# Another order of loads, small operations and first products at the start of an eight-core memory-attention and FP4 feed-forward kernel

## The chip, the cores and the metric

The kernel runs on the eight NeuronCores of one Trainium2 chip. Cores 2b and 2b+1 take the two halves of sequence b of four; nothing is exchanged between cores, and every core runs the same program on its own rows. The time is that of the slowest core, in microseconds of device time. The kernel before takes 289.74 us (median of three runs, 289.35 to 291.02).

## The reference

For each of four sequences of 1,024 tokens with 256 features, the reference computes a memory attention and then a feed-forward layer:

- Each token is normalised by its root mean square: `x * rsqrt(mean(x*x) + 1e-6)`, times a gain `store_norm_g` (in the attention's stored part) or `retrieve_norm_g` (in its queries).
- Keys and values are `ss @ w_kv`, for 8 heads of 128. A two-layer memory `silu(k @ w0) @ w1` is differentiated against the values, chunk by chunk of 64 tokens, with a learned step size per token and head. The gradients are scanned over the 16 chunks with two learned gates (momentum and decay), which gives each chunk its own updated `w0` and `w1`.
- Queries go through the updated memory, are normalised, gated, combined by `w_combine`, and added to the tokens. A layer norm follows.
- A feed-forward layer with FP4-quantised activations and weights (`silu(gate) * up`, then down), added to its input, and a second layer norm.

## The kernel before

**Tiles.** A core holds a window of 1,088 tokens as nine tiles of up to 128 tokens (128 on the partitions): tiles 0 to 3 come before its own rows, tiles 4 to 7 are its own, tile 8 has 64 rows for shifted queries. The 8 heads are worked on in two groups of four, so that one step is one tile and one group, a 128x512 operand. Steps 0 to 7 (`N0` = 8) handle tiles 0 to 3, the other eight handle the core's own tiles; after that comes the feed-forward layer.

**Order.** There is no scheduler: each engine's program is written out by hand, each engine runs its instructions strictly in the written order, and engines meet at counted semaphores. SyncE issues all loads, one after the other, in one queue.

**The start.** This is the stretch that the diff touches. The names in it:

- `keys_raw`, `values_raw`: 128x2x512 pieces of `w_kv` for a group of heads, the two halves `k` = 0, 1 being the two halves of the 256 features. They lie in memory that the tile `W` uses later, so the trace calls them `W` (for the second group also `x`). DVE scales them by the gain `sg` and splits them into a high and a low part: `keys_high` and `keys_low` (L794, L800, out `wkv_high`, `wkv_low`), `values_high` and `values_low` (L804, L810).
- `xw`, the window of tokens, lies in memory named `wgu` in the trace. ScalarE sums the squares of a tile's rows (`token_squares`, L504), GpSimd adds eps and raises to the power -0.5 (`token_scale`, L380 and L382), DVE multiplies (`normalise`, L791), TensorE transposes (`tokens_to_columns`, L1229) and ScalarE copies to `yT` (`columns`, L512). The nine tiles go in groups 0, 1 to 3, and 4 to 8 (`XGROUPS`); the numbers 0, 1 and 2 of these groups are the arguments.
- `cur_high`, `cur_low`: the transposed tile of the current step, as two parts. Step 0's are made by ScalarE (L517) and DVE (`first_columns_low`, L821), later ones by GpSimd (`load_cur`, L400, L402).
- `turned_keys` (PE L1234, ACT L521) transposes the raw keys; `hidden_weights` (PE L1241, ACT L526, DVE L816, out `wkm_high`, `wkm_low`) multiplies them with `w0`, so that the memory's first layer `h1` is one product with the tokens. `keys`, `h1` and `values` are all `project`, six products of 128x512 at L1279.
- `keep_clock` (L1434): transposes of the identity matrix into an unused bank, which compute nothing that is used.
- `logits` (L1248): a tile's logits for gates and step sizes; they need `wl`, eight small products on GpSimd (L390) of the small weights `wsm`. DVE copies them out (`chunk_logits_out`, L825), TensorE sums them by chunk (L1266), ScalarE takes tanh (L545 for step sizes, L551 for gates), and DVE turns them into step sizes (`step_scale`, L829).
- `output_gradient` (L894, out `dp`): the difference between prediction and values times the step size, step by step. `dp(0)` is its first instance; `weigh_chunks` (L833 to L864) comes right behind it on DVE.

## Time and profile before

The profiled execution took 290.05 us. Its span, from the first to the last instruction of the slowest core, is 288.3 us, so 1.75 us lie outside the span.

| engine | busy us | share of span |
|---|---|---|
| PE (TensorE matmul) | 273.1 | 95% |
| PEld (weight load) | 237.9 | 83% |
| DVE (VectorE) | 231.2 | 80% |
| ACT (ScalarE) | 127.4 | 44% |
| POOL (GpSimd) | 107.8 | 37% |

The chain of work that ended last lies on PE for 69% of the span and on DVE for 19%; 5% is issue, 3% ACT, 2% DMA. The loads fill about the first 42 us. A busy PE is not a useful PE: `keep_clock` counts as busy.

How the rows are to be read: a timeline row has the start in us, the duration in us, the engine, the line in the kernel before, the operation, what it writes and reads, and how many alike follow one another; in brackets stands how long the engine had been idle and what it waited for. The end of a row is modelled for a matmul, so the start of the next row says better when PE was done.

### The profile page before, as it was taken

How to read it: one execution, taken by the hardware profiler on the slowest of the kernel's cores; microseconds unless marked ns; L12 is line 12 of the kernel's file. 1: busy time of each engine (PE TensorE's matmuls, PEld its weight loads, DVE VectorE, ACT ScalarE, POOL GpSimd, SP SyncE). 2: the span in 40 equal slices, each digit the busy share in tenths (PEclk: the TensorE clock that was granted, in tenths of full speed). 3: DMA queues.
4: the chain of work that ended last, by engine and by line, in shares of the span. 5: the costliest groups of instructions: out<-in, count | busy, mean ns of one | idle time of the engine just before them, and what ended most of it. 6: DMA issues, size and time to landing. Idle time of an engine off the chain costs nothing.

```text
span 288.3 us, 5439 instructions; the slowest of 8 cores (286.1 to 288.3 us)
## 1 busy us (share of the span) xinstructions
PE 273.1 (95%) x2035; PEld 237.9 (83%) x2035; DVE 231.2 (80%) x518; ACT 127.4 (44%) x322; POOL 107.8 (37%) x135
## 2 busy tenths in 40 slices
PE   5999989999999999989999999999999999997993
PEld 5897969999989899877989889998889896774662
DVE  0648998797768784798979989798965979899985
ACT  2575454854582450625253342616334242525430
POOL 3182765155145020133534526174341526320112
PEclk9999999999999999999999999999999999999999
DMA  6899420000000000000000000000000000000002
GB/s 150 180 297 271 169 72 1 2 0 2 0 0 2 0 1 2 1 2 0 2 0 2 1 2 0 2 0 2 1 2 0 2 2 0 0 5 0 0 0 73
DMA packets 8249, 9.03 MB, mean 31 GB/s; under 512 B 1888, under 2 KB 6688, under 8 KB 8224
## 3 DMA queue, kind: packets, MB, share of 16 engines
q1 hardware_dynamic: 8224, 8.69, 10.8%
q8 instruction: 16, 0.26, 0.4%
q14 instruction: 9, 0.07, 0.1%
HBM read 8.17 MB, written 0.52 MB: 30 GB/s over the span
## 4 chain that ended last, share of the span: by engine, by line
PE 69%; DVE 19%; issue 5%; ACT 3%; DMA 2%; POOL 1%; POOLq 0%; SPq 0%; DVEq 0%; ACTq 0%
PE bank L1279 18%; PE bank L1342 9%; PE bank L1306 5%; PE bank L1363 5%; PE bank L1410 5%; PE bank L1318 4%; PE bank L1312 4%; PE bank L1375 4%; PE bank L1426 3%; PE bank L1398 3%; PE bank L1384 3%; PE bank L1355 2%; DMA W<-L_attn_w_kv 2%; DVE U L1038 1%; PE bank L1241 1%
## 5 line engine op out<-in xcount | busy, mean ns | idle before, releaser
L434 POOL TENSOR_TENSOR W<-U,w 128x512 f32<-128x512 f32 x32 | 41.3, 1290 | 29.6 <-DVE U L1038 29.5
L1038 DVE SCALAR_TENSOR_TENSOR U<-U,gates,mom 128x256 f32<-128x256 f32 x64 | 31.4, 531 | 0.0
L1025 DVE SCALAR_TENSOR_TENSOR mom<-mom,gates,bank 128x256 f32<-128x256 f32 x64 | 27.6, 472 | 1.2 <-PE bank L1410 1.2
L1279 PE MATMUL bank<-wkv_high,cur_high 128*128 128x512 f32 x64 | 28.0, 437 | 0.5 <-DVE cur_low L821 0.4
L416 POOL TENSOR_TENSOR vrs<-vss,neghalf 128x4 f32<-128x4 f32 x8 | 8.3, 1042 | 45.3 <-DVE vss L913 45.3
L1279 PE MATMUL bank<-wkv_low,cur_high 128*128 128x512 f32 x64 | 25.3, 395 | 0.0
L1279 PE MATMUL bank<-wkv_high,cur_low 128*128 128x512 f32 x64 | 25.3, 395 | 0.0
L1426 PE MATMUL bank<-wgu,raw_gate 128*128 128x320 f32 (+1 forms) x64 | 20.7, 464 | 0.6 <-ACT raw_gate L601 0.6
L400 POOL CAST cur_high<-yT 128x256 fp32r<-128x256 f32 x11 | 5.9, 541 | 40.4 <-PE bank L1279 28.3
L1312 PE MATMUL bank<-w,turned 128*128 128x128 f32 x128 | 17.3, 278 | 0.0
L1318 PE MATMUL bank<-w1T,turned 128*128 128x128 f32 x128 | 17.3, 278 | 0.0
L1312 PEld LDWEIGHTS bank<-w,turned 128*128 128x128 f32 x128 | 16.1, 191 | 1.1 <-ACT turned L651 0.3
L1426 PEld LDWEIGHTS bank<-wgu,raw_gate 128*128 128x128 f32 x64 | 11.5, 190 | 6.0 <-ACT raw_gate L601 0.8
L606 ACT ACTIVATE qT<-bank 128x512 f32<-128x512 f32 x8 | 4.8, 599 | 26.2 <-PE bank L1363 26.2
L1363 PE MATMUL bank<-yT,wq 128*128 128x128 f32 x128 | 16.3, 280 | 0.0
L1058 DVE SCALAR_TENSOR_TENSOR dh<-dsl,bank 128x512 f32<-128x512 f32 x12 | 8.2, 685 | 10.1 <-PE bank L1318 10.1
L1318 PEld LDWEIGHTS bank<-w1T,turned 128*128 128x128 f32 x128 | 15.7, 192 | 0.1
L1363 PEld LDWEIGHTS bank<-yT,wq 128*128 128x128 f32 x128 | 14.9, 192 | 0.8
L1375 PEld LDWEIGHTS bank<-qT,W 128*128 128x128 f32 x128 | 15.1, 192 | 0.3 <-issue 0.2
L1375 PE MATMUL bank<-qT,W 128*128 128x64 f32 x128 | 15.3, 271 | 0.0
L894 DVE TENSOR_TENSOR dp<-bank,lrg 128x512 f32<-128x512 f32 x16 | 11.0, 686 | 5.3 <-PE bank L1312 5.3
L586 ACT ACTIVATE W<-bank,half_weight 128x128 f32<-128x128 f32 x48 | 13.1, 383 | 4.8 <-PE bank L1279 4.8
(200 smaller groups left out, 721.4 us busy)
## 6 DMA issues: line engine op xcount, KB each, us to landing
W<-L_attn_w_kv SPq DMA_DIRECT2D x2, 512.0 KB, 8.6
mom<-L_attn_w_combine SPq DMA_DIRECT2D x1, 1024.0 KB, 13.2
wq<-L_attn_w_q SPq DMA_DIRECT2D x1, 1024.0 KB, 14.4
raw_down<-L_ffn_w_down SPq DMA_DIRECT2D x1, 704.0 KB, 10.5
raw_gate<-L_ffn_w_gate SPq DMA_DIRECT2D x1, 640.0 KB, 8.9
raw_up<-L_ffn_w_up SPq DMA_DIRECT2D x1, 640.0 KB, 8.4
W<-L_attn_w_kv SPq DMA_DIRECT2D x2, 256.0 KB, 4.2
wgu<-window SPq DMA_DIRECT2D x1, 512.0 KB, 7.6
```

The lines of the kernel that those rows point to most:

```text
L434: nc.gpsimd.tensor_tensor(W_v[:, h:h + 2, c, :], u, w01[:, None, :].broadcast_to([P, 2, 2 * DH]), ALU.add).then_inc(pool_W, 1)
L1025: nc.vector.scalar_tensor_tensor(out=mom_v[:, h, :], in0=mom_v[:, h, :], scalar=gates_v[:, h, chunk:chunk + 1], in1=dW_bank[pair][c][:, e ...
L1038: nc.vector.scalar_tensor_tensor(out=u_new, in0=u_old, scalar=gates_v[:, H + h, chunk:chunk + 1], in1=mom_v[:, h, :], op0=ALU.mult, op1=AL ...
L1279: ins = mm(dst[:, :], cur_v[load % 2][x][:, k, :], w[y][:, k, c0:c0 + GW], start=(k == 0 and j == 0), stop=(stop and k == KD - 1 and j == ...
L1306: ins = tr(b_T[:, h * DH:(h + 1) * DH], src[:, h * DH:(h + 1) * DH], ident[:, :])
L1312: ins = mm(b_pred[:, hs], turned[:, hs], w01[:, DH:2 * DH], start=False, stop=(h == HPG - 1))
L1318: ins = mm(b_mix[:, hs], turned[:, hs], w1T[:, :], start=True, stop=True)
L1342: ins = mm(sum_bank[s][pair][:, (2 * e + layer) * DH:(2 * e + layer + 1) * DH], left[:, s, hs], right[:, hs], start=(i == 0 and layer == 0 ...
L1363: ins = mm(b_mix[:, h * DH:(h + 1) * DH], wq_v[:, k, c0:c0 + DH], yT_v[:, k, col:col + P], start=(k == 0), stop=(k == KD - 1))
L1375: ins = mm(b_x[:, q], W_v[:, hg * HPG + h, c, 0:DH], qT[hg][:, q], start=True, stop=True)
L1410: ins = mm(dW_bank[pair][c][:, (2 * e + layer) * DH:(2 * e + layer + 1) * DH], left[r, hs], right[r, hs], start=True, stop=True)
L1426: ins = mm(dst[:, 0:c1 - c0], xT[j][:, k, :], wgu[:, k, part * I_FF + c0:part * I_FF + c1], start=(k == 0), stop=(k == KD - 1))
```

## The change

The diff moves work in the first 25 us on all five queues and removes one kind of instruction. Its lines from 316 on are shifted in the new file.

- SyncE: tile 0 of the window is loaded first, then half 0 of the keys, the gain, half 1. The first group's value weights come ahead of the five small loads.
- Eps: `xw` gets a 257th column per tile, filled once with `(RMS_EPS * D) ** 0.5`; the sum of squares with scale 1/16 then holds eps already, and the three additions on GpSimd go.
- TensorE: 22 clock transposes ahead of the first tile's transposes, then the raw keys and `keys(0)`, which waits for each half of `wkv_low` in turn, then `hidden_weights`, tiles 1 to 3, and `h1(0)`; `keys(1)` and the transposes of `a1` come ahead of `values(0)`.
- ScalarE, GpSimd, DVE: their orders follow.

On DVE the start of the program read before as follows (`wkv` with `sg` are keys, with `minus_sg` values; `wgu` is a tile's normalisation):

```order
L794 TENSOR_SCALAR wkv_high<-W,sg 128x512 x2
L800 SCALAR_TENSOR_TENSOR wkv_low<-W,sg,wkv_high 128x512 x2
L791 TENSOR_SCALAR wgu<-wgu,rstd 128x256
L821 TENSOR_TENSOR cur_low<-bank,cur_high 128x256
L816 SCALAR_TENSOR_TENSOR wkm_low<-bank,sg,wkm_high 128x512 x2
L804 TENSOR_SCALAR wkv_high<-W,minus_sg 128x512 x2
L791 TENSOR_SCALAR wgu<-wgu,rstd 128x256 x3
```

And now, in the new file's lines:

```order
L796 TENSOR_SCALAR wkv_high<-W,sg 128x512
L793 TENSOR_SCALAR wgu<-wgu,rstd 128x256
L796 TENSOR_SCALAR wkv_high<-W,sg 128x512
L802 SCALAR_TENSOR_TENSOR wkv_low<-W,sg,wkv_high 128x512
L823 TENSOR_TENSOR cur_low<-bank,cur_high 128x256
L802 SCALAR_TENSOR_TENSOR wkv_low<-W,sg,wkv_high 128x512
L793 TENSOR_SCALAR wgu<-wgu,rstd 128x256 x3
L818 SCALAR_TENSOR_TENSOR wkm_low<-bank,sg,wkm_high 128x512 x2
```

The first tile's normalisation moved between the two halves of the keys, and that of tiles 1 to 3 moved ahead of `wkm_low` and of both value parts.

A little further on in DVE's program, up to `dp(0)` (`U` is the copied logits, `lrg` the step sizes), there stood before:

```order
L810 SCALAR_TENSOR_TENSOR wkv_low<-W,minus_sg,wkv_high 128x512 x2
L839 SCALAR_TENSOR_TENSOR dsl<-a_0,th 128x512
L825 COPY U<-bank 128x64
L791 TENSOR_SCALAR wgu<-wgu,rstd 128x256 x4
L791 TENSOR_SCALAR wgu<-wgu,rstd 64x256
L829 TENSOR_SCALAR lrg<-lrg 128x4x8
L894 TENSOR_TENSOR dp<-bank,lrg 128x512
```

And now:

```order
L812 SCALAR_TENSOR_TENSOR wkv_low<-W,minus_sg,wkv_high 128x512 x2
L841 SCALAR_TENSOR_TENSOR dsl<-a_0,th 128x512
L827 COPY U<-bank 128x64
L831 TENSOR_SCALAR lrg<-lrg 128x4x8
L793 TENSOR_SCALAR wgu<-wgu,rstd 128x256 x4
L793 TENSOR_SCALAR wgu<-wgu,rstd 64x256
L897 TENSOR_TENSOR dp<-bank,lrg 128x512
```

The step sizes moved ahead of the normalisation of tiles 4 to 8.

On PE, behind the end of `h1(0)` (its last product reads `cur_low`), stood before the clock transposes and those of tiles 1 to 3, and then `values(0)`:

```order
L1279 MATMUL bank<-wkm_high,cur_low 128x512
L1434 MATMUL bank<-ident 128x128 x8
L1229 MATMUL bank<-ident,wgu 128x128 x6
L1434 MATMUL bank<-ident 128x128 x6
L1279 MATMUL bank<-wkv_high,cur_high 128x512
```

Now they stand behind `hidden_weights` and ahead of `h1(0)`:

```order
L1244 MATMUL bank<-w,U 128x128 x8
L1439 MATMUL bank<-ident 128x128 x4
L1232 MATMUL bank<-ident,wgu 128x128 x6
L1439 MATMUL bank<-ident 128x128 x4
L1284 MATMUL bank<-wkm_high,cur_high 128x512
```

Of 14 clock transposes behind `h1(0)` none is left there; eight stand ahead of it, and `keys(1)` and the four transposes of `a1` follow it.

The diff, cut to its core:

```diff
@@ -165,9 +165,10 @@
...
-        xw = wgu_all[:, 0:XT * D].rearrange("p (t d) -> p t d", t=XT)
+        xw_eps = wgu_all[:, 0:XT * (D + 1)].rearrange("p (t d) -> p t d", t=XT)
+        xw = xw_eps[:, :, 0:D]
         SQUARES = 4
-        squares = wd_all[:, 0:SQUARES * D].rearrange("p (t d) -> p t d", t=SQUARES)
+        squares = wd_all[:, 0:SQUARES * (D + 1)].rearrange("p (t d) -> p t d", t=SQUARES)
...
@@ -323,16 +324,17 @@
                 sp.dma_start(values_raw[hg],
                              in_rows[:, :, DI + hg * GW:DI + (hg + 1) * GW]).then_inc(v_in[hg], 16)
-            for k in range(KD):
+            window_in(0, 0, 1)
+            sp.dma_start(keys_raw[0][:, 0, :], in_rows[:, 0, 0:GW]).then_inc(k_in[0], 16)
+            sp.dma_start(sg[:, :], store_g).then_inc(sg_in, 16)
+            for k in range(1, KD):
                 sp.dma_start(keys_raw[0][:, k, :], in_rows[:, k, 0:GW]).then_inc(k_in[k], 16)
-            sp.dma_start(sg[:, :], store_g).then_inc(sg_in, 16)
-            window_in(0, 0, 1)
             sp.dma_start(w01[:, 0:DH], mem_w0).then_inc(w0_in, 16)
             window_in(1, 1, PRE)
+            values_in(0)
             sp.dma_start(rg[:, :], retrieve_g).then_inc(small_in, 16)
             for j, w in enumerate((w_mom, w_decay, w_step, w_gate)):
                 sp.dma_start(wsm_v[:, :, j, :], w.rearrange("(k p) h -> p k h", p=P)).then_inc(small_in, 16)
-            values_in(0)
             sp.dma_start(w01[:, DH:2 * DH], mem_w1).then_inc(w1_in, 16)
             window_in(2, PRE, T)
             sp.dma_start(xw[0:YB - S, T, :], window[S:YB, :]).then_inc(x_in[2], 16)
...
@@ -363,32 +365,23 @@
             nc.gpsimd.affine_select(out=ident[:, :], in_=ident[:, :], compare_op=ALU.not_equal, fill=1.0, base=0,
                                     pattern=[[-1, P]], channel_multiplier=1).then_inc(ident_set, 1)
             pool.wait_ge(ident_set, 1)
-            consts = ((neghalf[:, :], -0.5), (ssq[:, T:XT], 1.0), (ones, 1.0), (raw_gate[LASTM:P, (MT - 1) * D:MT * D], 0.0),
+            consts = ((neghalf[:, :], -0.5), (xw_eps[:, :, D:D + 1], (RMS_EPS * D) ** 0.5), (ssq[:, T:XT], 1.0), (ones, 1.0), (raw_gate[LASTM:P, (MT - 1) * D:MT * D], 0.0),
...
+            def token_scale(g):
+
+                t0, t1 = XGROUPS[g]
+                pool.wait_ge(sq_done, t1)
+                nc.gpsimd.tensor_tensor(rstd[:, t0:t1], ssq[:, t0:t1], neghalf[:, t0:t1], ALU.pow).then_inc(rstd_done, 1)
+
+            token_scale(0)
             pool.wait_ge(sg_in, 16)
             nc.gpsimd.tensor_scalar(minus_sg[:, :], sg[:, :], -1.0, None, ALU.mult).then_inc(sg_set, 1)
-
-            def token_scale(g):
-
-                t0, t1 = XGROUPS[g]
-                pool.wait_ge(sq_done, t1)
-                nc.gpsimd.tensor_scalar(ssq[:, t0:t1], ssq[:, t0:t1], RMS_EPS, None, ALU.add).then_inc(eps_added, 1)
-                pool.wait_ge(eps_added, g + 1)
-                nc.gpsimd.tensor_tensor(rstd[:, t0:t1], ssq[:, t0:t1], neghalf[:, t0:t1], ALU.pow).then_inc(rstd_done, 1)
-
-            token_scale(0)
             token_scale(1)
-
-            pool.wait_ge(small_in, 16 * 5)
-            for kind, gain, sign in ((0, sg, 1.0), (1, sg, -1.0), (2, sg, 1.0), (3, rg, 1.0)):
-                for k in range(KD):
-                    nc.gpsimd.tensor_scalar(wl_v[:, k, kind, :], wsm_v[:, k, kind, :], gain[:, k:k + 1], sign,
-                                            ALU.mult, ALU.mult).then_inc(wl_set, 1)
             def load_cur(load):
@@ -435,6 +428,11 @@
                                             w01[:, None, :].broadcast_to([P, 2, 2 * DH]), ALU.add).then_inc(pool_W, 1)
             load_cur(1)
+            pool.wait_ge(small_in, 16 * 5)
+            for kind, gain, sign in ((0, sg, 1.0), (1, sg, -1.0), (2, sg, 1.0), (3, rg, 1.0)):
+                for k in range(KD):
+                    nc.gpsimd.tensor_scalar(wl_v[:, k, kind, :], wsm_v[:, k, kind, :], gain[:, k:k + 1], sign,
+                                            ALU.mult, ALU.mult).then_inc(wl_set, 1)
             token_scale(2)
             for n in range(N0):
                 if n + 2 <= N0:
...
@@ -501,7 +499,7 @@
                     rows = tile_rows(t)
                     if t >= SQUARES:
                         act.wait_ge(sq_done, t - SQUARES + 1)
-                    nc.scalar.activation(squares[0:rows, t % SQUARES, :], xw[0:rows, t, :], ACT.Square, scale=D ** -0.5,
+                    nc.scalar.activation(squares[0:rows, t % SQUARES, :], xw_eps[0:rows, t, :], ACT.Square, scale=D ** -0.5,
                                          accum_out=ssq[0:rows, t:t + 1]).then_inc(sq_done, 1)
             def columns(t0, t1):
@@ -526,17 +524,13 @@
                 nc.scalar.activation(wkm_v[0][:, k, hg * GW:(hg + 1) * GW], prep_bank[hg][k][:, :], ACT.Copy,
                                      scale=sg[:, k:k + 1]).then_inc(wkm_high, 1)
-            turned_keys(0, 0)
-            turned_keys(0, 1)
             token_squares(0)
-            act.wait_ge(sg_in, 16)
-            hidden_weights(0, 0)
             first_columns()
-            hidden_weights(0, 1)
-            token_squares(1)
-
+            for k in range(KD):
+                turned_keys(0, k)
             act.wait_ge(cur_low, 1)
             columns(*XGROUPS[0])
+            token_squares(1)
             def rates_before():
@@ -639,24 +633,32 @@
                 for h in range(h0, h1):
                     nc.scalar.activation(wc_v[0][:, h, :], comb_v[:, h, :], ACT.Copy, scale=gam[:, h:h + 1]).then_inc(wc_high, 1)
+            def hidden_columns(n):
+                act.wait_ge(pe_a1T, n + 1)
+                nc.scalar.activation(turned[:, :], b_T[:, :], ACT.Copy).then_inc(act_a1T, 1)
+
+            keys(0)
+            act.wait_ge(sg_in, 16)
+            for k in range(KD):
+                hidden_weights(0, k)
+            columns(*XGROUPS[1])
             silu(0)
-            keys(0)
             one_more(0)
-            columns(*XGROUPS[1])
             token_squares(2)
+            hidden_columns(0)
             rates_before()
             turned_w1()
+            gates_before()
             for n in range(N0):
-                act.wait_ge(pe_a1T, n + 1)
-                nc.scalar.activation(turned[:, :], b_T[:, :], ACT.Copy).then_inc(act_a1T, 1)
-                if n == 0:
-                    gates_before()
-                    columns(*XGROUPS[2])
+                if n > 0:
+                    hidden_columns(n)
                 if n == N0 - 1:
                     square_weights(n - 1)
                 if n + 1 == EARLY:
                     act.wait_ge(weights_set, 6)
                 keys(n + 1)
+                if n == 0:
+                    columns(*XGROUPS[2])
                 silu(n + 1)
                 if n == 0:
                     for k in range(KD):
@@ -865,28 +867,29 @@
 
             dve.wait_ge(sg_in, 16)
-            for k in range(KD):
-                dve.wait_ge(k_in[k], 16)
-                keys_high(0, k)
-            for k in range(KD):
-                keys_low(0, k)
+            dve.wait_ge(k_in[0], 16)
+            keys_high(0, 0)
             normalise(0, *XGROUPS[0])
+            dve.wait_ge(k_in[1], 16)
+            keys_high(0, 1)
+            keys_low(0, 0)
             first_columns_low()
+            keys_low(0, 1)
+            normalise(1, *XGROUPS[1])
             for k in range(KD):
                 hidden_weights_low(0, k)
             dve.wait_ge(sg_set, 1)
             dve.wait_ge(v_in[0], 16)
             for k in range(KD):
                 values_high(0, k)
-            normalise(1, *XGROUPS[1])
             for k in range(KD):
                 values_low(0, k)
             slope_part(0)
             dve.wait_ge(logits_pe, 1)
             chunk_logits_out(0, PRE)
-            normalise(2, *XGROUPS[2])
             dve.wait_ge(lr_act, 1)
             step_scale(0, PRE)
+            normalise(2, *XGROUPS[2])
             def output_gradient(n):
                 i, hg = tile_of(n), group_of(n)
@@ -1268,13 +1271,15 @@
             SPLIT = ((0, 0), (0, 1), (1, 0))
-            def project(dst, n, w, c0, stop=True):
+            def project(dst, n, w, c0, stop=True, made=None):
                 load = n if n < N0 else N0 + (n - N0) // HG
                 if load == 0:
                     pe.wait_ge(cur_low, 1)
                 else:
                     pe.wait_ge(pool_cur, 2 * load)
                 for k in range(KD):
+                    if made is not None:
+                        pe.wait_ge(made, k + 1)
                     for j, (x, y) in enumerate(SPLIT):
                         ins = mm(dst[:, :], cur_v[load % 2][x][:, k, :], w[y][:, k, c0:c0 + GW], start=(k == 0 and j == 0),
                                  stop=(stop and k == KD - 1 and j == len(SPLIT) - 1))
@@ -1290,9 +1295,9 @@
                 project(b_h1, n, wkm_v, group_of(n) * GW).then_inc(pe_h1, 1)
             def keys(n):
-                if n in (0, PRE):
-                    pe.wait_ge(k_low, KD * (group_of(n) + 1))
-                project(b_mix, n, wkv_v, group_of(n) * GW).then_inc(pe_k, 1)
+                if n == PRE:
+                    pe.wait_ge(k_low, KD * HG)
+                project(b_mix, n, wkv_v, group_of(n) * GW, made=k_low if n == 0 else None).then_inc(pe_k, 1)
             def values(n):
                 if n in (0, PRE):
@@ -1434,23 +1439,23 @@
                     tr(region, ident[:, :], ident[:, :])
             unused = b_logits[:, 0:P]
-            keep_clock(unused, 12)
+            keep_clock(unused, 22)
+            tokens_to_columns(*XGROUPS[0])
             for k in range(KD):
                 pe.wait_ge(k_in[k], 16)
                 turned_keys(0, k)
-            keep_clock(unused, 4)
+            keys(0)
             pe.wait_ge(w0_in, 16)
             for k in range(KD):
                 hidden_weights(0, k)
-            tokens_to_columns(*XGROUPS[0])
-            keep_clock(unused, 6)
-            keys(0)
+            keep_clock(unused, 4)
+            tokens_to_columns(*XGROUPS[1])
+            keep_clock(unused, 4)
             h1(0)
-            keep_clock(unused, 8)
-
-            pe.wait_ge(yT_set, 1)
-            tokens_to_columns(*XGROUPS[1])
-            keep_clock(unused, 6)
+            pe.wait_ge(act_k, 1)
+            keys(1)
+            pe.wait_ge(act_a1, 1)
+            transpose_heads(a1[0]).then_inc(pe_a1T, 1)
             values(0)
             pe.wait_ge(wl_set, KINDS * KD)
             for t in range(PRE):
@@ -1461,13 +1466,11 @@
             pe.wait_ge(yT_set, PRE)
             tr(b_w1T, w01[:, DH:2 * DH], ident[:, :]).then_inc(w1T_pe, 1)
             for n in range(N0):
-                pe.wait_ge(act_a1, n + 1)
-                transpose_heads(a1[n % 2]).then_inc(pe_a1T, 1)
                 if n >= 1:
+                    pe.wait_ge(act_a1, n + 1)
+                    transpose_heads(a1[n % 2]).then_inc(pe_a1T, 1)
                     pe.wait_ge(dve_dh1, n)
-                else:
-                    pe.wait_ge(act_k, 1)
-                keys(n + 1)
+                    keys(n + 1)
                 if n == 0:
                     pe.wait_ge(const_set, CONSTS)
                     pe.wait_ge(logits_out, 1)
```

## Rows read from the trace of the kernel before

**Rows 1.** Spans of two of the eight cores: us from first to last instruction, granted clock.

```profile
core 1: 286.1 us, clock 1.000
core 7: 288.3 us, clock 0.998
```

**Rows 2.** Timeline of DVE, core 7, the first 25 us.

```profile
6.78 0.88 DVE L794 TENSOR_SCALAR wkv_high<-W,sg 128x512 fp32r<-128x512 f32 x2 [6.78 <-DMA sg<-L_attn_store_norm_g]
7.57 1.41 DVE L800 SCALAR_TENSOR_TENSOR wkv_low<-W,sg,wkv_high 128x512 fp32r<-128x512 f32 x2
...
12.42 1.40 DVE L816 SCALAR_TENSOR_TENSOR wkm_low<-bank,sg,wkm_high 128x512 fp32r<-128x512 f32 x2
...
15.38 0.93 DVE L791 TENSOR_SCALAR wgu<-wgu,rstd 128x256 f32<-128x256 f32 x3 [0.78 <-POOL rstd L382]
...
21.11 0.22 DVE L825 COPY U<-bank 128x64 f32<-128x64 f32 x1 [2.54 <-PE bank L1248]
22.25 2.07 DVE L791 TENSOR_SCALAR wgu<-wgu,rstd 128x256 f32<-128x256 f32 x5 [0.91 <-POOL rstd L382]
...
24.63 0.69 DVE L894 TENSOR_TENSOR dp<-bank,lrg 128x512 f32<-128x512 f32 x1 [0.22 <-PE bank L1312]
```

**Rows 3.** Timeline of DVE, core 1: its `dp(0)`.

```profile
22.33 0.69 DVE L894 TENSOR_TENSOR dp<-bank,lrg 128x512 f32<-128x512 f32 x1 [0.43 <-PE bank L1312]
```

**Rows 4.** Chain that ended last, core 7: start, us, what.

```profile
1.15 5.40 DMA W<-L_attn_w_kv
...
24.63 0.10 DVE dp L894
```

**Rows 5.** Stretches of core 7: us, busy PE, PEld, DVE, ACT, POOL (counts), clock, DMA.

```profile
24.63:42.17 17.54, 16.45 (x117) 14.28 (x115) 16.71 (x46) 10.40 (x25) 9.56 (x9) 1.00 0.51 168
```

**Rows 6.** Timeline of PE, core 7.

```profile
6.60 1.11 PE L1234 MATMUL bank<-ident,W 128*128 128x128 f32 x4 [1.40 <-DMA W<-L_attn_w_kv]
...
8.36 3.04 PE L1241 MATMUL bank<-w,U 128*128 128x128 f32 x16
...
14.12 0.40 PE L1279 MATMUL bank<-wkm_high,cur_high 128*128 128x512 f32 x1
...
15.53 1.03 PE L1434 MATMUL bank<-ident 128*128 128x128 f32 x8
...
17.72 0.50 PE L1279 MATMUL bank<-wkv_high,cur_high 128*128 128x512 f32 x1
...
20.92 0.31 PE L1462 MATMUL bank<-ident,w 128*128 128x128 f32 x1
```

**Rows 7.** Timeline of SyncE, core 7: when loads were issued.

```profile
0.72 0.85 SPq L327 DMA_DIRECT2D W<-L_attn_w_kv  x2
...
2.09 0.43 SPq L318 DMA_DIRECT2D wgu<-window  x1
...
3.03 0.43 SPq L318 DMA_DIRECT2D wgu<-window  x1
```

**Rows 8.** Loads of core 7: KB each, median us from issue to landing.

```profile
wgu<-window SPq DMA_DIRECT2D x1, 384.0 KB, 5.4
wgu<-window SPq DMA_DIRECT2D x1, 128.0 KB, 4.9
```

**Rows 9.** The two loads of keys (L327) on core 7.

```profile
DMA to landing us min/median/max: 2.9/4.2/5.4
```

**Rows 10.** Timeline of ACT, core 7.

```profile
12.51 0.41 ACT L504 ACTIVATE wd<-wgu 128x256 f32<-128x256 f32 x1
...
21.43 0.20 ACT L545 ACTIVATE lrg<-bank 128x32 f32<-128x32 f32 x1 [0.83 <-DVE U L825]
```

**Rows 11.** Timeline of POOL, core 7.

```profile
13.90 0.40 POOL L380 TENSOR_SCALAR ssq<-ssq 128x3 f32<-128x3 f32 x1 [4.16 <-ACT wd L504]
14.38 0.97 POOL L382 TENSOR_TENSOR rstd<-ssq,neghalf 128x3 f32<-128x3 f32 x1
```

**Rows 12.** Timeline of PE, core 0: the same 16 products.

```profile
7.42 2.05 PE L1241 MATMUL bank<-w,U 128*128 128x128 f32 x16 [0.82 <-DMA w<-L_attn_mem_w]
```

8 lines of the change are left out of this document (4 added, 4 removed).

## The prediction

> **What bounds the kernel now.** I read the spans of the cores first, then the timelines of the engines over the first 25 us, core by core, then the chain of waits, then the loads. Core 7 is the slowest with 288.3 us, core 1 is among the fastest with 286.1 [rows 1]. The reader should look for the first place at which they differ by those 2.2 us. It is `dp(0)` on DVE: 24.63 on core 7 [rows 2] and 22.33 on core 1 [rows 3]. Taken from the spans this leaves 263.67 and 263.77 us, so everything behind `dp(0)` takes the same time wherever that starts, and the time is the latest `dp(0)` of all cores + 263.7 + the 1.75 us outside the span. The chain of waits says why: from 24.63 on it runs on DVE [rows 4], which is busy for 16.71 of the 17.54 us up to the end of `dp(1)` [rows 5]. So the question is when `dp(0)` starts on the slowest core, and that is the start-up.
>
> The start-up of core 7 waits first for its keys: the chain's first long piece is the second half of the keys, which lands at 1.15 + 5.40 = 6.55 [rows 4], and PE stands idle 1.40 us for it [rows 6]. After that PE is the thread: `hidden_weights` 3.04 us, `h1(0)` at 14.12, 2.19 us of clock transposes and of those of tiles 1 to 3 (15.53 to 17.72), `values(0)` and logits to 20.92 [rows 6]. Then DVE copies the logits at 21.11, waits for GpSimd until 22.25, normalises five tiles and reaches `dp(0)` [rows 2].
>
> **The change on the slowest core, step by step.**
>
> *Loads.* Before, four loads stand first: 256 KB, 256 KB, 1 KB and tile 0 with 128 KB; the last of them was issued at 2.09 and landed 4.9 later, at 7.0 [rows 7, 8]. The change issues the same four in another order, the second keys half last. I take 7.0 for it. Bounds: 6.55 (no later than before) and 2.09 + 5.4 = 7.5 (its own old delay from its new issue). Tile 0, now issued at 0.72, lands at about 0.72 + 2.9 = 3.6, the delay of the quicker key load [rows 7, 9]. Its squares, its scale and, behind the gain and `keys_high` of half 0 (0.44, half of 0.88 [rows 2]), its normalisation are over by about 6; the gain lay at 6.78 before behind both halves [rows 2] and now follows one, so it lands between 3.6 and 6.78, and only above 6.2 would it cost anything.
>
> *DVE and ACT up to the squares of tiles 1 to 3.* DVE waits for the second half at 7.0, with its whole program queued behind that wait. Then `keys_high` 0.44 and `keys_low` of half 0, 0.70 (half of 1.41 [rows 2]): 8.15. `cur_low` has no row here; a tile's normalisation takes 0.31 and a 512-wide part 0.70 [rows 2]; I take 0.45: 8.6. ACT copies the tile to `yT` (0.20 for 32 columns, 0.41 for a square of the same 256 [rows 10]; I take 0.4), and the squares start at 9.0, against 12.51 before [rows 10]. The second window load lies there at 3.03 + 5.4 = 8.4 [rows 7, 8].
>
> *From the squares to `h1(0)`.* Before, 2.87 us passed from the squares at 12.51 to the normalisation at 15.38 [rows 2, 10]. The added eps took 0.48 of it, from 13.90 to 14.38 [rows 11], so 2.39 are left: 11.4. The normalisation is 0.93, then, in DVE's new order behind it, `wkm_low` 1.40 [rows 2]: 13.7, and `h1(0)` starts at 13.75. Here most of the 3.5 us is given away: before, `h1(0)` did not wait for the normalisation and started at 14.12 [rows 6]. The gain is 0.37. Meanwhile PE does `keys(0)` (1.41, as `h1` from 14.12 to 15.53 [rows 6]) from 8.65 and `hidden_weights` in 2.05 [rows 12], to 12.1; ACT's `wkm_high` is ready at about 12.8, and the second `wkm_low` starts at 13.0. That cover is 0.2 us.
>
> *From `h1(0)` to the logits.* Before 20.92 - 14.12 = 6.80. Now `h1(0)` 1.41, `keys(1)` 1.41, four transposes of `a1`, `values(0)` and the logits. The 20 transposes in 2.19 us give 0.11 each, so 0.44; values and logits are 20.92 - 17.72 = 3.20 [rows 6]. Sum 6.46, and the logits end at 20.2. The 2.19 us leave this place, but `keys(1)` and `a1` came to it.
>
> *From the logits to `dp(0)`.* Copy 0.19 later, tanh 0.32 behind that and 0.20 long [rows 2, 6, 10], step sizes at most as long as the copy, 0.2, then five tiles in 2.07 [rows 2]: 20.2 + 0.19 + 0.32 + 0.20 + 0.2 + 2.07, about 23.1. DVE's old wait for GpSimd until 22.25 goes: the five squares now follow `one_more` on ACT at about 16.8, and their scale is ready near 20.2, 0.8 us ahead of its use.
>
> *What I cost at nothing.* The 257th column is one element in a square and one fill of nine elements on GpSimd, hidden behind tile 0's landing; uncovered it costs less than the 0.48 of an eps addition. Ten more clock transposes at the start cost at most 10 x 0.19 (3.04 over 16 [rows 6]) and PE has nothing else until tile 0 is normalised. `keys(0)` now waits between its halves for the second `wkv_low`, ready at 8.6 + 0.70, when its first half ends: 0 to 0.1, with `hidden_weights` queued behind. The value weights come earlier, the small weights later, by one 512 KB load; their products on GpSimd are wanted at 18.5 and by my chain done at 17.7. If that cover goes, each us costs a us.
>
> The sum is 24.63 - 23.1 = 1.5 us. From the profiled 290.05 that gives 288.55; the median of the runs shown is 0.31 lower, 289.74, so I forecast 288.2, with 287.6 to 288.6 of its own (gain 1.1 to 2.1).
>
> **The rivals.**
>
> *Loads land later.* The chain hangs on the second keys half until the squares, one us for one. At 7.5 the gain is 1.0; if the value weights right behind crowd the queue for another half us, 0.5. Time 288.7 to 289.2. For it speaks that its issue moves from 1.15 to 2.09; against it that the bytes ahead are the same.
>
> *Loads as on other cores.* If the keys come as on core 1, the second window load at 8.4 sets the squares: 0.55 earlier, gain 2.1 or a little more, 287.6 to 287.2. Against it speaks that all cores must then be early.
> Tile rows now start every 1,028 bytes in SBUF instead of every 1,024; all of this trace's window loads have the old pitch, and the 384 KB landed 1.4 us behind the 128 KB (8.4 and 7.0 [rows 7, 8]). The Trainium skill, in "DMA: Bandwidth & Descriptors", section "How a descriptor splits into AXI transactions", says that a descriptor is cut into 256-byte transactions and that one which doesn't start at a multiple of 256 bytes needs one more. If that holds for the written side, a 1 KB row takes five for four, a quarter of 1.4 us, an estimate of 0.35; no row here shows it. By that rule this rival would give 287.6 to 288.0, while my forecast would stay, since the squares wait until 9.0 and not 8.4.
>
> *Nothing is won.* PE, not DVE, could bound the stretch behind `dp(0)`, as it is busy for 16.45 of 17.54 us [rows 5]. Against it: DVE's busy 16.71 is more, and PE's products before `dp(0)` end earlier still. Time 289.7.
>
> *Slower: PE at its lower rate.* On core 7 the 16 products of `hidden_weights` take 3.04 us after PE had stood idle, on core 0 2.05 [rows 6, 12]; the granted clock says 0.998 over the span [rows 1], so the row's duration has to tell the level. The change leaves PE with ten transposes of work (1.1 us) between the clock transposes and 8.65. If it is, or falls, at 1.2 GHz there, `hidden_weights` costs 1.0 more, the 12 products of `keys(0)` and `h1(0)` (2.82 at the higher level) up to 2.8 more: 1.0 to 3.8 lost. I take 3.2, nearer to the halved rate. It decides from 1.5 lost; at 3.2 the time is 289.74 + 1.7 = 291.4. Against it: the 22 transposes run without a break, and on core 0 the idle 0.82 us ahead of the row [rows 12] did no harm.
>
> **How the numbers follow.** Forecast 0.46, later loads 0.24, earlier loads 0.16, nothing won 0.05, lower rate 0.09. A measurement of this kernel can tell 0.5%, that is 1.45 us, from no change: 288.29 is the border. Some two thirds of the forecast's own range lie below it, 0.30; with the earlier loads the chance of faster is 0.46. Slower is nearly all of the lower rate, 0.08; the rest is 0.46. The range that holds the time 8 times in 10 goes from 287.0 (earlier loads, with half a us to spare for handoffs I sized long) to 289.6 (later loads at their worst, with some rate lost).
>
> **What would show it.** On core 7 the squares of tiles 1 to 3 near 9.0, `h1(0)` near 13.75, the logits' end near 20.2 and `dp(0)` near 23.1; and span minus `dp(0)` at 263.7 on every core. `hidden_weights` near 2.05 on cores that had 3.04. I am wrong if another core is the latest for a reason not named, if `h1(0)` starts below 13 or above 15, or if the stretch behind `dp(0)` changes length.

## The result and the profile after

The changed kernel is slower, by about 0.6%. Its six undisturbed runs take 291.24 to 292.80 us, nine of the kernel before, on the same chip, 289.35 to 291.51: a ratio of 1.0059 [1.0037, 1.0081]. (Three more runs, in which cores of a die ran at a granted clock of about 0.90, took 309 to 310 us and are left out.) The forecast was 288.2 us, its range ended at 289.6.

The profiled execution took 292.80 us. Spans of four of its cores (us, mean granted clock), which answer to [rows 1]:

```profile
core 0: 285.9 us, clock 0.998
core 1: 291.0 us, clock 0.984
core 4: 290.3 us, clock 0.984
core 7: 286.9 us, clock 0.990
```

Core 7, on which the forecast was worked out, did become 1.4 us faster. Cores 1 and 4 became 4.9 and 3.6 us slower. DVE of core 7, lines that answer to [rows 2]:

```profile
5.35 0.49 DVE L796 TENSOR_SCALAR wkv_high<-W,sg 128x512 fp32r<-128x512 f32 x1 [5.35 <-DMA sg<-L_attn_store_norm_g]
...
11.86 0.88 DVE L793 TENSOR_SCALAR wgu<-wgu,rstd 128x256 f32<-128x256 f32 x3 [3.54 <-POOL rstd L379]
12.66 1.40 DVE L818 SCALAR_TENSOR_TENSOR wkm_low<-bank,sg,wkm_high 128x512 fp32r<-128x512 f32 x2
...
20.76 0.23 DVE L827 COPY U<-bank 128x64 f32<-128x64 f32 x1 [2.46 <-PE bank L1251]
21.31 0.75 DVE L831 TENSOR_SCALAR lrg<-lrg 128x32 f32<-128x32 f32 x1 [0.33 <-ACT lrg L539]
21.98 1.39 DVE L793 TENSOR_SCALAR wgu<-wgu,rstd 128x256 f32<-128x256 f32 x5
23.52 0.69 DVE L897 TENSOR_TENSOR dp<-bank,lrg 128x512 f32<-128x512 f32 x1 [0.15 <-PE bank L1317]
```

DVE of core 1, where [rows 3] showed `dp(0)` at 22.33 before:

```profile
8.63 0.49 DVE L796 TENSOR_SCALAR wkv_high<-W,sg 128x512 fp32r<-128x512 f32 x1 [8.63 <-DMA sg<-L_attn_store_norm_g]
9.03 0.35 DVE L793 TENSOR_SCALAR wgu<-wgu,rstd 128x256 f32<-128x256 f32 x1
...
27.37 0.68 DVE L897 TENSOR_TENSOR dp<-bank,lrg 128x512 f32<-128x512 f32 x1
```

The first wait is the reading that matters: the gain lands at 8.63, and tile 0, in SBUF since 2.8, is normalised behind it. The chain of waits of core 1 (start, us, what) begins there too, where [rows 4] began with the keys:

```profile
1.62 6.98 DMA sg<-L_attn_store_norm_g
10.12 1.71 PE bank L1237 x8
11.83 2.56 PE bank L1284 x6
14.39 2.26 PE bank L1244 x16
```

The loads of the two cores, KB and us from issue to landing, first core 1, then core 0 (the keys' row is the mean of two):

```profile
W<-L_attn_w_kv SPq DMA_DIRECT2D x2, 256.0 KB, 6.9
wgu<-window SPq DMA_DIRECT2D x1, 128.0 KB, 2.1
sg<-L_attn_store_norm_g SPq DMA_DIRECT2D x1, 1.0 KB, 7.0
```

```profile
W<-L_attn_w_kv SPq DMA_DIRECT2D x2, 256.0 KB, 3.8
wgu<-window SPq DMA_DIRECT2D x1, 128.0 KB, 2.0
sg<-L_attn_store_norm_g SPq DMA_DIRECT2D x1, 1.0 KB, 3.0
```

Tile 0 takes 2.0 to 2.2 us on every core, where [rows 8] had 4.9. The gain behind it takes 7.0 us on core 1 and 6.2 on core 4, but 2.9 to 3.7 on the other six. What PE makes of it, core 1:

```profile
1.51 4.31 PE L1439 MATMUL bank<-ident 128*128 128x128 f32 x22 [1.51 <-POOL ident L365]
9.43 0.69 PE L1232 MATMUL bank<-ident,wgu 128*128 128x128 f32 x2 [3.61 <-DVE wgu L793]
...
11.48 0.78 PE L1284 MATMUL bank<-wkv_high,cur_high 128*128 128x512 f32 x1
...
14.19 2.46 PE L1244 MATMUL bank<-w,U 128*128 128x128 f32 x16
16.48 0.60 PE L1439 MATMUL bank<-ident 128*128 128x128 f32 x4
```

And core 0:

```profile
7.97 0.50 PE L1284 MATMUL bank<-wkv_high,cur_high 128*128 128x512 f32 x1 [0.86 <-DVE cur_low L823]
...
9.48 1.95 PE L1244 MATMUL bank<-w,U 128*128 128x128 f32 x16
11.27 0.60 PE L1439 MATMUL bank<-ident 128*128 128x128 f32 x4
```

By these starts core 1 is 3.51 us late at `keys(0)`, `keys(0)` then takes 2.71 us instead of 1.51, and `hidden_weights` 2.29 instead of 1.79. That is 3.51 + 1.20 + 0.50 = 5.21, and from there to `dp(0)` (27.37 against 22.16) nothing is added. The stretches of core 1 (us, busy time by engine, granted clock, DMA share, GB/s) show what the 1.70 are:

```profile
5.80:9.40 3.60, 0.02 (x1) 0.00 (x0) 0.77 (x3) 0.00 (x0) 0.52 (x1) 0.87 0.83 242
9.40:11.40 2.00, 1.97 (x9) 1.97 (x10) 1.86 (x4) 0.77 (x2) 0.00 (x0) 0.50 0.71 163
11.40:14.20 2.80, 2.80 (x9) 2.22 (x9) 0.26 (x1) 2.27 (x9) 0.19 (x1) 0.50 0.65 199
...
16.50:18.00 1.50, 1.50 (x16) 1.44 (x14) 1.34 (x2) 1.35 (x5) 0.21 (x1) 1.00 0.92 275
```

The first 17 transposes of core 1 start 0.21 us apart and the last five 0.11: PE begins at the lower rate and reaches the higher one at 5.0. Then it idled 3.61 us, the granted clock fell to 0.50 (1.2 of 2.4 GHz), and it was back at 1.00 by 16.5. The Trainium skill, "TensorE: Matmul & The Clock Gate", section "Part 1: The HAM clock gate", says that the throttled state is the default and that activity releases it; the trace agrees.

Which cores come late changes from run to run. The spans of all cores over the undisturbed runs (48 spans of the changed kernel, 184 of the kernel before beside e1 to e4) tell the whole result: the median core takes 287.0 us after and 286.9 before. The median slowest core takes 289.7 after and 288.2 before. Spans above 288.5 are 29% after, 4% before. The typical core won nothing, and the tail grew.

### The profile page after: what moved, and what is told of

The parts are those of the page before. It is cut to its first block, busy times and chain, and to the rows that moved or that the text cites. A ratio compares the mean times of both kernels' runs of the same rounds, so it can differ in the third digit from the quotient of the medians.

```text
span 291.0 us, 5424 instructions; the slowest of 8 cores (285.9 to 291.0 us)
## 1 busy us (share of the span) xinstructions
PE 273.3 (94%) x2029; PEld 238.0 (82%) x2029; DVE 231.6 (80%) x518; ACT 127.9 (44%) x322; POOL 107.3 (37%) x133
## 4 chain that ended last, share of the span: by engine, by line
PE 68%; DVE 20%; issue 5%; ACT 3%; DMA 2%; POOL 1%; SPq 0%; POOLq 0%; DVEq 0%; ACTq 0%
PE bank L1284 18%; PE bank L1347 9%; PE bank L1311 5%; PE bank L1368 5%; PE bank L1415 5%; PE bank L1323 4%; PE bank L1380 4%; PE bank L1317 4%; PE bank L1431 3%; PE bank L1403 3%; PE bank L1389 3%; DMA sg<-L_attn_store_norm_g 2%; PE bank L1360 2%; DVE U L1041 1%; DVE x L950 1%
```

## The experiments

"Late gain" is the latest landing of the gain on any core of the profiled execution, in us; the spans are taken over all undisturbed runs. e1 to e4, e5 to e8 and e9 to e12 ran on three chips, and each ratio is to the kernel before on the same chip; the row of the kernel before has its spans beside e1 to e4. Beside e5 to e8 they were 287.1 and 288.0, beside e9 to e12 287.2 and 288.5.

| kernel | ratio to before [95%] | median core, median slowest core, us | late gain | latest `dp(0)` |
|---|---|---|---|---|
| before | 1 | 286.9, 288.2 | 6.78 | 24.63 |
| changed | 1.0059 [1.0037, 1.0081] | 287.0, 289.7 | 8.63 | 27.37 |
| e1 before, new loads | 1.0071 [1.0054, 1.0088] | 289.2, 290.0 | 8.91 | 26.97 |
| e2 changed, old loads | 1.0066 [1.0046, 1.0086] | 287.4, 290.1 | 6.74 | 26.95 |
| e3 value weights back | 1.0039 [1.0027, 1.0051] | 286.8, 289.2 | 7.88 | 25.49 |
| e4 44 clock transposes | 1.0014 [0.9995, 1.0032] | 287.9, 288.8 | 8.09 | 25.03 |
| e5 tile 0 second | 1.0014 [0.9994, 1.0035] | 286.8, 288.3 | 6.59 | 25.11 |
| e6 tile normalised first | 0.9970 [0.9949, 0.9991] | 286.8, 287.3 | 7.86 | 24.12 |
| e7 before, eps column | 0.9990 [0.9974, 1.0007] | 287.0, 287.9 | 5.72 | 24.42 |
| e8 tile on ACT's queue | 1.0100 [1.0075, 1.0125] | 289.4, 290.6 | 6.65 | 28.07 |
| e9 gain behind keys | 0.9979 [0.9961, 0.9997] | 287.1, 288.2 | 7.80 | 23.96 |
| e10 e6, values forward | 0.9972 [0.9953, 0.9991] | 287.1, 288.0 | 8.19 | 24.36 |
| e11 e6, no filler | 1.0025 [1.0006, 1.0043] | 287.5, 289.4 | 7.58 | 26.02 |
| e12 hidden weights first | 0.9961 [0.9943, 0.9980] | 286.9, 287.4 | 8.27 | 25.34 |

**First question: the loads, the engines' order, or PE's clock.** The first theory was that the new order of loads makes the loss by itself. Its rival was that the engines' new order does, by leaving PE nothing to do until the tile is normalised.

e1: the kernel before with the new order of loads alone.

```diff
-            for k in range(KD):
-                sp.dma_start(keys_raw[0][:, k, :], ...)
-            sp.dma_start(sg[:, :], store_g)
             window_in(0, 0, 1)
+            sp.dma_start(keys_raw[0][:, 0, :], ...)
+            sp.dma_start(sg[:, :], store_g)
+            for k in range(1, KD):
+                sp.dma_start(keys_raw[0][:, k, :], ...)
```

> Every engine as in the kernel before; only SyncE issues the loads in the new order. Theory A (the new order of loads makes the keys and the gain land about 3 us late on two or three cores, whatever the engines do): cores with the gain landing at 7.5 or later again, their dp(0) at 26 or later, time 291 to 293. Theory B (loads are late on a few cores in either order, and the new order of the engines makes more of it: everything stands behind the gain, PE idles and falls to its lower clock): time 289.5 to 290.5, as before, and the value weights no longer make PE wait on any core.

The median core loses about 2.2 us. The old programs want both keys halves first, and the second now lands at 6.7 to 7.4 on six cores; cores 0 and 7 have the gain only at 8.00 and 8.91. PE waits for that half and works at the lower rate for longer: on six cores the rate rises only at 8.97 to 12.25, in the kernel before on two (10.27 and 10.65).

e2: the changed kernel with the old order of loads (e1's lines the other way round).

> Every engine as in the changed kernel; only SyncE issues the loads in the old order. Theory A: the late landings shrink to the old ones (second keys half at most 6.6, gain at most 6.8), latest dp(0) 23 to 24, time 288.0 to 289.3. Theory B: as the changed kernel, 291 to 292.7, with PE idle over 3 us on some core and keys(0) at half the rate there.

No gain is later than 6.74, and the loss is the same. Tile 0, now fourth in the queue, is normalised at 7.2 to 8.2, and PE idles 1.2 to 3.0 us for it. PE of core 6, the latest:

```profile
8.52 0.69 PE L1231 MATMUL bank<-ident,wgu 128*128 128x128 f32 x2 [2.99 <-DVE wgu L792]
...
10.57 0.78 PE L1283 MATMUL bank<-wkv_high,cur_high 128*128 128x512 f32 x1
11.14 0.63 PE L1283 MATMUL bank<-wkv_low,cur_high 128*128 128x512 f32 x1
```

From the second on the products follow one another at 0.43 us, the lower rate. So each half of the change is slower alone, and neither theory holds alone. What the two have in common, on their latest cores, is a wait of PE of 2 us and more (4.41 us on core 7 of e1, 2.99 on core 6 of e2) and products at half rate behind it.

e3: the changed kernel with the value weights behind the small loads again.

```diff
-            values_in(0)
             sp.dma_start(rg[:, :], retrieve_g)
             ...
+            values_in(0)
```

> The changed kernel, but the first group's value weights are issued behind the five small loads, as before; tile 0 stays the first load. Under theory A this tells which part of the order does it: if the value weights crowd the queue, late landings go and the time is 288 to 289.3; if it is tile 0 ahead of the keys, the time stays at 291 to 292.7. Theory B: 291 to 292.7.

Cores are late here as well (gain at 6.95 to 7.88 on four); the interval meets that of the changed kernel. e10 below settles this part.

e4: the changed kernel with 44 clock transposes at the start.

```diff
-            keep_clock(unused, 22)
+            keep_clock(unused, 44)
```

> The changed kernel with 44 clock transposes at the start of PE instead of 22, so that PE works to about 8. It takes away the lower clock and leaves the late loads. If the lower clock is some 2.4 us of a late core's loss (keys(0) 2.7 instead of 1.4, hidden_weights 2.3 instead of 1.8, ten transposes 1.4 instead of 1.1 less): late cores at 288.6 to 289, undisturbed cores up to 1 us later than 286.5, time 288.6 to 290. If the loads alone make the loss: 291 or more.

Loads are late on three cores again. On core 6 the gain lands at 8.09, yet `keys(0)` takes 1.50 and `dp(0)` is at 24.77, where core 4 of the changed kernel, with the gain at 7.86, had 26.67. The price is that PE reaches tile 0 only at 7.75 to 9.22: the median core loses 0.9 us, while the slowest gains as much. On a late core the lower rate is thus worth about 2 us, more than half of the 3.6 us that core 4 lost. The time, 290.63 in the median, stayed above the 288.6 to 290 expected.

**Second question: can the late loads be taken out of the way?** The theory now: tile 0 lies in SBUF at 2.8, but DVE normalises it behind its wait for the gain, so on a core with late loads PE goes idle and its clock falls. The rival: late keys alone make the late cores late.

e5: tile 0 second, behind half 0 of the keys.

```diff
-            window_in(0, 0, 1)
             sp.dma_start(keys_raw[0][:, 0, :], in_rows[:, 0, 0:GW]).then_inc(k_in[0], 16)
+            window_in(0, 0, 1)
```

> The changed kernel with half 0 of the keys issued first and tile 0 second. If tile 0 at the head of the queue is what pushes the keys and the gain back on two or three cores, the gain lands by 6.8 on all eight cores, as before, no dp(0) is later than 25, and the ratio to the kernel before is 1.000 to 1.003. If some cores' first loads are late whatever stands first and the engines' new order only exposes it, the gain still lands at 8 or later on one to three cores and the ratio stays at 1.004 or above.

The gain is at 6.59 or earlier on all cores; one `dp(0)` misses the bound of 25, with 25.11 on core 3, where the clock falls to 0.50 behind an idle stretch of 1.65 us. With tile 0 first on SyncE's queue, the latest gain is at 7.58 to 8.91 in each of the nine profiled runs (changed, e1, e3, e4, e6, e9 to e12). With half 0 of the keys first, it is at 5.72 to 6.78 (before, e2, e5, e7).

e6: e3, and tile 0 normalised ahead of the wait for the gain, with clock transposes on both sides of its transposes.

```diff
+            normalise(0, *XGROUPS[0])
             dve.wait_ge(sg_in, 16)
             ...
             keys_high(0, 0)
-            normalise(0, *XGROUPS[0])
+            first_columns_low()
             ...
             keys_low(0, 0)
-            first_columns_low()
...
-            keep_clock(unused, 22)
+            keep_clock(unused, 14)
             tokens_to_columns(*XGROUPS[0])
+            keep_clock(unused, 14)
```

> The changed kernel with the value weights behind the small loads again, tile 0 normalised on DVE ahead of its wait for the gain, and 14 clock transposes on either side of the tile's transposes in place of 22 ahead of them. If the loss is that everything on DVE and so on PE stands behind the gain, and PE then loses its clock, tile 0 is normalised by 4.5 on every core, PE's longest idle stretch up to keys(0) is under 1.5 us, the latest dp(0) is 24.7 or earlier and the ratio is 0.996 to 1.001. If late keys alone set the late cores, dp(0) is at 25.5 or later on some core and the ratio is 1.003 or above.

This version beats both kernels: 289.03 to 289.23 us in its eleven undisturbed runs, against a median of 289.84 of the kernel before beside it (the changed kernel, measured against it in other runs, stands at 1.0059). Tile 0's normalisation starts at 4.83 to 4.85 on every core, a little later than the 4.5 expected; PE's longest idle stretch up to `keys(0)` is 0.82 us. Its loads are late too. DVE and PE of core 3:

```profile
4.83 0.35 DVE L793 TENSOR_SCALAR wgu<-wgu,rstd 128x256 f32<-128x256 f32 x1 [4.83 <-POOL rstd L379]
7.86 0.48 DVE L796 TENSOR_SCALAR wkv_high<-W,sg 128x512 fp32r<-128x512 f32 x1 [2.68 <-DMA sg<-L_attn_store_norm_g]
...
24.12 0.69 DVE L897 TENSOR_TENSOR dp<-bank,lrg 128x512 f32<-128x512 f32 x1
```

```profile
1.52 3.25 PE L1439 MATMUL bank<-ident 128*128 128x128 f32 x14 [1.52 <-POOL ident L365]
...
5.64 1.69 PE L1439 MATMUL bank<-ident 128*128 128x128 f32 x14
7.70 1.38 PE L1237 MATMUL bank<-ident,W 128*128 128x128 f32 x8 [0.38 <-DMA W<-L_attn_w_kv]
9.88 0.47 PE L1284 MATMUL bank<-wkv_high,cur_high 128*128 128x512 f32 x1 [0.80 <-DVE wkv_low L802]
10.19 0.39 PE L1284 MATMUL bank<-wkv_low,cur_high 128*128 128x512 f32 x1
...
11.35 1.95 PE L1244 MATMUL bank<-w,U 128*128 128x128 f32 x16
```

The gain lands at 7.86 as on core 4 of the changed kernel; `dp(0)` is at 24.12 and not at 26.67.

e11: e6 without the 14 transposes behind the tile, to tell order and clock apart.

```diff
             tokens_to_columns(*XGROUPS[0])
-            keep_clock(unused, 14)
```

> The run with tile 0 normalised first, without the 14 clock transposes behind the tile's transposes, so that PE idles from about 5.9 to the keys. If PE's granted clock is what late loads cost, PE idles 1 to 2.5 us there, late cores show 0.5 to 0.9 granted behind it and dp(0) at 25 or later, and the ratio is 1.003 to 1.007. If the order on DVE was the whole gain, the ratio stays within 0.002 of 0.997.

Core 3 is again a late one, with the gain 0.28 us earlier than above, and so a pair with it. DVE, then PE, then one stretch:

```profile
7.58 0.49 DVE L796 TENSOR_SCALAR wkv_high<-W,sg 128x512 fp32r<-128x512 f32 x1 [2.39 <-DMA sg<-L_attn_store_norm_g]
...
26.02 0.69 DVE L897 TENSOR_TENSOR dp<-bank,lrg 128x512 f32<-128x512 f32 x1 [0.22 <-PE bank L1317]
```

```profile
1.52 3.25 PE L1439 MATMUL bank<-ident 128*128 128x128 f32 x14 [1.52 <-POOL ident L365]
5.24 0.69 PE L1232 MATMUL bank<-ident,wgu 128*128 128x128 f32 x2 [0.48 <-DVE wgu L793]
7.41 1.97 PE L1237 MATMUL bank<-ident,W 128*128 128x128 f32 x8 [1.48 <-DMA W<-L_attn_w_kv]
9.60 0.77 PE L1284 MATMUL bank<-wkv_high,cur_high 128*128 128x512 f32 x1 [0.22 <-DVE wkv_low L802]
10.16 0.63 PE L1284 MATMUL bank<-wkv_low,cur_high 128*128 128x512 f32 x1
...
12.29 2.70 PE L1244 MATMUL bank<-w,U 128*128 128x128 f32 x16
```

```profile
9.50:11.40 1.90, 1.80 (x4) 1.49 (x5) 0.61 (x1) 1.90 (x8) 0.00 (x0) 1.00 1.01 134
```

`keys(0)` takes 12.29 - 9.60 = 2.69 us against 11.35 - 9.88 = 1.47, and `dp(0)` comes 1.90 us later although the loads came earlier. The ratio goes from 0.9970 to 1.0025, just under the 1.003 that the clock's theory had asked for. PE's rate is the cause shown, and DVE's order with only the 14 transposes ahead of the tile does not save the time; that order with the changed kernel's 22 was not run.

The granted clock of the stretch reads 1.00 all the same. On this core the first clock record of the trace is at 13.86, and the column counts 1.00 up to it; the distance of equal products tells the level. The 14 transposes at the start are 0.21 us apart, those of the keys too, and only at 13.9, within `hidden_weights`, does that become 0.11. So on core 3 PE did not fall behind its idle stretch, it had not risen yet. On the same core of e6 the 14 transposes behind the tile are 0.11 apart: the rate had risen by then. Of the other cores of e11, four rise at 10.6 to 11.0 only, and three had risen by 5.8 and fell to 0.50 between 7.76 and 9.21. `keys(0)` is wholly or mostly at the lower rate on all eight, but the four cores with early loads still reach `dp(0)` at 23.48 to 23.74: in e11 it takes late loads and the lower rate together to make a late core.

The other runs agree. In the kernel before, the changed one, e1 to e3, e5, e8, e11 and e12 some core does part of `keys(0)` or `hidden_weights` at the lower rate, and in each the latest `dp(0)`, 24.63 to 28.07, is on such a core. In e4, e6, e7, e9 and e10 no core does, and the latest is at 23.96 to 25.03.

e10: e6 with the value weights ahead of the small loads (e3's lines the other way round).

> The run with tile 0 normalised first, but the value weights ahead of the small loads again, as in the changed kernel. If their 512 KB crowd the loads issued just ahead of them, the second keys half and the second window load land 0.5 us later, and the ratio is 0.999 to 1.001 in place of 0.997. If their place cost nothing and the difference between the earlier two runs was chance, the ratio is 0.996 to 0.998.

No cost of their place can be seen.

e7: the kernel before with the eps column alone.

```diff
-            consts = ((neghalf[:, :], -0.5), (ssq[:, T:XT], 1.0), ...
+            consts = ((neghalf[:, :], -0.5), (xw_eps[:, :, D:D + 1], (RMS_EPS * D) ** 0.5), (ssq[:, T:XT], 1.0), ...
...
-                nc.gpsimd.tensor_scalar(ssq[:, t0:t1], ssq[:, t0:t1], RMS_EPS, None, ALU.add).then_inc(eps_added, 1)
```

> The kernel before with eps as a 257th column and nothing else. By the prediction's working the scale of tiles 1 to 3 comes 0.48 us earlier, but it is off the path on most cores: ratio 0.998 to 1.000, landings of the window as before. If rows at a pitch of 1,028 bytes made the window's loads slower, they would land later by 0.35 us or more and the ratio would be 1.001 to 1.003.

No effect can be measured. The 384 KB of the window land a median of 5.1 us after their issue, 5.05 before, so the rows at a pitch of 1,028 bytes are not 0.35 us slower: the estimate that the forecast made from the Trainium skill, "DMA: Bandwidth & Descriptors", section "How a descriptor splits into AXI transactions", does not show in these landings.

e8: e6 with tile 0 issued by ScalarE.

```diff
-            window_in(0, 0, 1)
...
+            nc.scalar.dma_start(xw[:, 0:1, :], window[0:P, :].rearrange("(t p) d -> p t d", p=P))
```

> As the run with tile 0 normalised first, but tile 0 is issued by ScalarE on its own queue, and SyncE begins with the keys. If a place in SyncE's queue is what the keys lost, both keys halves and the gain land as in the kernel before or earlier (gain at 4 to 6.8), tile 0 by 4.5, the latest dp(0) is 24 or earlier and the ratio is 0.992 to 0.998. If the queues only share what is slow at the start, the gain lands as late as with tile 0 first, at 8 or later on some core, and the ratio is that of the other run within 0.002.

Both expectations missed. The keys and the gain do land by 6.65, but tile 0, issued at the same time as before, lands 4.0 to 5.8 us after its issue, 4.7 on core 0. ScalarE of core 0:

```profile
0.73 0.40 ACTq L491 DMA_DIRECT2D wgu<-window  x1
...
5.45 0.42 ACT L502 ACTIVATE wd<-wgu 128x257 f32<-128x257 f32 x1 [2.79 <-DMA wgu<-window]
```

PE idles 1.7 to 3.4 us for it on all eight cores, and seven are late (`dp(0)` at 25.47 to 28.07). Core 6, the only one whose rate had risen by then (at 4.98) and did not fall, has 24.04. The Trainium skill, "DMA: Bandwidth & Descriptors", section "Issuing engines are not separate DMA queues", says that transfers of all issuing engines share the same 16 DMA engines and interleave; the trace agrees, as a queue of its own gave tile 0 no head start.

e9 and e12: e6 with the gain behind both keys halves, and e6 with `hidden_weights` ahead of `keys(0)` on PE and ScalarE.

> The run with tile 0 normalised first, and the gain issued behind both halves of the keys. If the second keys half sets keys(0) on undisturbed cores, as the forecast said, it lands about half a us earlier (by 6.5 instead of 6.7 to 7.1), dp(0) of those cores comes 0.2 to 0.5 earlier and the ratio is 0.995 to 0.997. If the start is set by tiles 1 to 3 (squares, scale, wkm_low) instead, dp(0) and the ratio stay at 0.997.

> The run with tile 0 normalised first, with hidden_weights ahead of keys(0) on PE and ScalarE. If late keys still cost through the wait for wkv_low (0.8 us of idle PE on the late cores), that wait goes, dp(0) of the late cores comes 0.3 to 0.8 earlier, and the ratio is 0.994 to 0.997. If wkm_low waits behind the normalisation of tiles 1 to 3 on DVE anyway, nothing moves: 0.996 to 0.999.

e9 can't be told from e6; its `dp(0)` are at 22.66 to 23.96. In e12 the three cores with the latest gain (6.86 to 8.27) are at 22.97 to 23.98; two of them are 0.4 to 0.5 us earlier than cores of e6 and e10 with a gain as late, the third is not. But core 5, with its gain at 5.30, runs its 14 filler transposes at the lower rate, which rises only at 11.05 there, and has `dp(0)` at 25.34. The ratio, 0.9961, lies in both expected ranges and can't be told from e6's.

**Third question: what makes the loads behind tile 0 late?** Three kernels, one run of each, with e6's engines and another head of the queue. Theory: the first load is small and done before the next ones flow. Rival: the window as a source.

```diff
-            window_in(0, 0, 1)
+            sp.dma_start(keys_raw[0][:, 0, 0:GW // 2], ...)      # e13: 128 KB of keys, then half 1, gain, the rest
+            window_in(0, 0, PRE)                                 # e14: four tiles in one load
+            sp.dma_start(w01[:, 0:DH], mem_w0)                   # e15: w0, tile 0 behind the keys
```

> The engines of the run with tile 0 normalised first; the queue starts with a 128 KB piece of the first keys half, then the second half, the gain, the other 128 KB, tile 0. If a small load at the head opens the gap, the gain lands at 7.5 or later on one to three cores. If the window as a source does, the gain lands by 6.9 on all eight cores. The time itself is no test here, since tile 0 comes later.

> The same engines; the queue starts with tiles 0 to 3 in one load of 512 KB, then keys half 0, the gain, half 1. If a small load at the head opens the gap, no core stands out: the spread of the gain's landing over the cores is under 2 us (384 KB more stand ahead of it, so all are later). If the window as a source does, one to three cores are 2 us or more behind the others.

> The same engines; the queue starts with w0 (64 KB), then keys half 0, the gain, half 1, tile 0. If a small load at the head opens the gap, the gain lands at 7.5 or later on one to three cores. If the window as a source does, it lands by 6.9 on all.

From the gain's issue to its landing it takes 2.8 to 3.5 us in e13 on all eight cores; 4.3 to 5.7 in e14, with no core apart; and in e15 3.0 to 3.1 on four cores but 5.3 to 6.5 on the other four. The size falls by e13, the window by e15. The late cores appear where a small load of another tensor stands ahead of the keys, and not where a piece of the keys or a large load does. In the kernel before, two cores were 1.9 us late too (6.78 against 4.86), so it is not all or nothing. This describes the orders tried; what makes it stays open.

## Why the prediction was wrong

- **The base of the sum** failed first. It took the slowest core of one execution, 24.63 to 23.1 (its terms add up to 23.18), and called it the gain of the kernel. But of that execution's other cores three lay below 22.8 already, and core 2, at 24.60, had waited 2.69 us for the value weights, a wait that the sum does not hold. The median core gained nothing. A step that only a late core needs is worth what it does to the latest of eight, whichever that is in a run.
- **Loads** is the step that failed in size. It bounded the gain's landing by 3.6 and 6.78, from core 7 alone, because the bytes ahead are the same; it noted that a landing above 6.2 would cost. It was 5.35 on core 7 and 8.63 on core 1. The rival "Loads land later" had half a us for this; the gain came 3.97 us later on core 1 than on core 0, and `keys(0)` 3.51. The second half's 7.0 was 6.2 on core 7.
- **PE at its lower rate** was the rival that came about, at a chance of 0.09. The price was well bounded: 1.0 to 3.8, measured 1.70 at `keys(0)` and `hidden_weights`. That its time of 291.4 lies near the measured median of 291.53 is luck: it took 3.2 us for the rate and nothing for late loads, and 3.51 us of waiting stand beside the 1.70. It also read the slow `hidden_weights` of core 7 as what follows an idle stretch, but there PE had worked at the lower rate from its first transposes on, 0.21 us apart, and rose only at 10.65. The argument against it was wrong: it counted 1.1 us of work and an idle stretch like the 0.82 us of [rows 12], but the tile's transposes stand behind `normalise(0)`, that behind the gain, and so the idle stretch is as long as the gain is late, 3.61 us.
- **The chain from the squares on** held on core 7. Squares at 9.55 (9.0 said; they waited for the window's load, as a rival had it), `h1(0)` at 14.11 (13.75), from there to the logits' end 6.45 us (6.46), `dp(0)` 23.52 (23.1). That is partly luck, as two terms were off and nearly cancel: step sizes 0.75 instead of 0.2, five normalisations 1.39 instead of 2.07.
- **Span minus `dp(0)`** stayed at 263.3 to 263.8 on all eight cores (263.5 to 263.8 before), and `hidden_weights` took 1.95 on core 7 (3.04 before). On cores 1 and 4 it went up, to 2.46 and 2.54.
- **What was costed at nothing:** eps shows no cost in e7, and the place of the value weights none in e10.

## What to carry over

On a chip of eight cores the time is the latest of eight draws, so read the start-up on every core, and size a change of order by the worst landing of any load that it puts ahead of others. Let an engine do what has arrived before it waits for what has not: one wait on DVE for a 1 KB load held back a tile that had lain in SBUF for 6.2 us. And where PE may have to wait, price the rate behind the wait, not only the wait: here fourteen transposes that compute nothing were worth about half a per cent of the kernel.
